# Two-layer graph network on one core: first loads, idle-time transposes, and the order of the first ten and last nine turns

**Profile.** The page is one execution under the profiler, slowest core; times in us unless marked ns, Lnnn a source line. Parts: engine busy times, 40 slices in busy tenths (PEclk is TensorE's granted clock), DMA queues, the critical chain, the costliest instruction groups (busy, mean ns, idle before and its releaser), DMA issues. The chain is left out here.

```text
span 2241.6 us, 78295 instructions
## 1 busy us (share of the span) xinstructions
PE 2211.5 (99%) x29492; PEld 2120.6 (95%) x29492; DVE 1836.9 (82%) x6993; ACT 1934.4 (86%) x6478; POOL 1544.8 (69%) x1613
## 2 busy tenths in 40 slices
...
## 3 DMA queue, kind: packets, MB, share of 16 engines
q1 hardware_dynamic: 93632, 71.73, 10.5%
...
## 5 line engine op out<-in xcount | busy, mean ns | idle before, releaser
L881 POOL TENSOR_TENSOR probs<-probs,rinv 128x512 f32<-128x512 f32 x512 | 562.3, 1119 | 363.6 <-DVE rinv L737 363.6
L599 ACT ACTIVATE probs<-probs,negmax 128x128 f32<-128x128 f32 x2048 | 794.6, 394 | 7.8 <-DVE negmax L723 4.0
L599 ACT ACTIVATION_READ_ACCUMULATOR probs<-probs,negmax 128x1 f32 x2048 | 394.1, 192 | 0.0
L809 DVE TENSOR_TENSOR hT_low<-hidden,hT_high 128x512 fp32r<-128x512 f32 x256 | 267.7, 1047 | 42.0 <-ACT hT_high L640 41.9
L533 PE MATMUL ring_ps<-w_high,hT_high 128*128 128x256 f32 x1024 | 294.4, 288 | 1.2 <-DVE hT_low L809 1.2
L395 PE MATMUL ring_ps<-inT_C_high,w_high 128*128 128x256 f32 x1024 | 289.6, 283 | 0.6 <-DVE inT_C_low L694 0.6
L533 PE MATMUL ring_ps<-w_low,hT_high 128*128 128x256 f32 x1024 | 283.5, 277 | 0.0
L533 PE MATMUL ring_ps<-w_high,hT_low 128*128 128x256 f32 x1024 | 283.4, 277 | 0.0
L395 PE MATMUL ring_ps<-inT_C_low,w_high 128*128 128x256 f32 x1024 | 283.3, 277 | 0.0
L395 PE MATMUL ring_ps<-inT_C_high,w_low 128*128 128x256 f32 x1024 | 283.1, 276 | 0.0
L469 PE MATMUL ring_ps<-ident,probs 128*128 128x128 f32 x2048 | 269.6, 276 | 0.2
...
## 6 DMA issues: line engine op xcount, KB each, us to landing
...
out_dram<-x SPq DMA_DIRECT2D x128, 128.0 KB, 1.8
...
```

Of the source, the lines that this page charges most:

```text
L599: e = act.activation(probs[:, u, h, :], probs[:, u, h, :], ACT.Exp, bias=negmax[:, u, h:h + 1], scale=-1.0, accum_out=sums[:, u, h:h + 1])
L809: dve.tensor_tensor(hT[1][:, 2 * f:2 * f + 2, :], hidden[:, f % 2, :, :], hT[0][:, 2 * f:2 * f + 2, :], ALU.subtract).then_inc(s_h_low, 1)
L881: pool.tensor_tensor(probs[:, u, hs, :], probs[:, u, hs, :], rinv[:, u, hs].unsqueeze(2).to_broadcast([P, HR, P]), ALU.mult).then_inc(s_pr ...
```

**Old kernel.**

| what | us |
|---|---|
| median of three runs | 2246.26 |
| the profiled execution | 2243.45 |
| its span, as the profile has it | 2241.6 |
| PE (TensorE) busy | 2211.5 (99%) |
| ACT (ScalarE) busy | 1934.4 (86%) |
| DVE (VectorE) busy | 1836.9 (82%) |
| POOL (GpSimd) busy | 1544.8 (69%) |
| PE busy from 400 to 1800 us | 1400.00 |
| PE busy in the last 92 us (2150 to 2242) | 81.11 |

**Task.**

```python
# layer one, x (128, 128, 256), adj (128, 128, 128) of 0 and 1
q, k, v = x @ Wq.T + bq, x @ Wk.T + bk, x @ Wv.T + bv        # then 8 heads of 32
pros = softmax(where(adj == 0, -16384.0, q @ k.T))
z = v
for _ in range(4):
    z = 0.9 * (pros @ z) + 0.1 * v
x = layernorm(x + z) * gamma + beta
# layer two
nx = layernorm(x) * ln1_g + ln1_b
q, k, v = nx @ wq + bq, nx @ wk + bk, nx @ wv + bv
bias = where(adj > 0, 0.1 * adj * adj, -inf)
x1 = x + softmax(q @ k.T / sqrt(32) + bias) @ v @ wo + bo
n2 = layernorm(x1) * ln2_g + ln2_b
out = x1 + gelu(n2 @ w1 + b1) @ w2 + b2
```

**Patch.** ScalarE now issues the load of layer one's query weight ahead of all else, and SyncE no longer does. The columns of the two norms of layer two (`h1_col`, `g1_col`, `h2_col`, `g2_col`), which ScalarE issued first, are issued by SyncE with the weights that they belong to. TensorE runs 24 transposes of the unit matrix into the bank that the scores use later, before it waits for the first input. HEAD and TAIL have new orders of the same steps; of the two lists only the first lines of each are shown, with the line of the head that now holds `LB.0`. In the new head SyncE's entries come as `laA.0 laB.0 Lo.0 Lu.0 laA.1 lt.1 LB.0 ...`, before they came as `LB.0 laB.0 laA.0 Lo.0 Lu.0 laA.1 lt.1 ...`.

```diff
--- before.py
+++ after.py
@@ -24,6 +24,7 @@
 T = GB * P
 RING = 4
 HOPS = 4
+WARM = 24
 ALPHA = 0.1
 KEEP = 1.0 - ALPHA
 EPS = 1e-5
@@ -48,64 +49,64 @@
 
 HEAD_TURNS = 10
 HEAD = """
-xs.0 LB.0 Wq.0 eb.0 qA.0 mA00.0 msA.0 kA.0 mA01.0 vA.0 mA10.0 mA11.0 Wk.0 Wu1.0 eA00.0 xs.1 msA.1 wA0.0 sA.0 wA1.0
-laB.0 eA01.0 eA10.0 xs.2 eA11.0 rA0.0 msB.0 qA.1 kA.1 rA1.0 vA.1 Wo.0 pA00.0 xv.0 Wd1.0 pA01.0 pA10.0 pA11.0 mA00.1
...
+laA.0 laB.0 xs.0 eb.0 mA00.0 qA.0 kA.0 mA01.0 msA.0 Wu1.0 mA10.0 Wo.0 eA00.0 vA.0 eA01.0 eA10.0 mA11.0 lt.0 sA.0 rA0.0
+xs.1 eA11.0 msA.1 kA.1 vA.1 rA1.0 wA0.0 pA00.0 wA1.0 Wq.0 qA.1 xv.0 pA01.0 pA10.0 xs.2 Wd3.0 pA11.0 sA.1 wA0.1 mA00.1
+mA01.1 Wd2.0 mA10.1 z0.0 Lo.0 msA.2 eA00.1 wA1.1 eA01.1 h0.0 eA10.1 mA11.1 xv.1 z1.0 eA11.1 Lu.0 rA0.1 qA.2 h1.0 kA.2
+rA1.1 z2.0 Wd0.0 pA00.1 pA01.1 h2.0 pA10.1 laA.1 msB.0 pA11.1 Wu0.0 i0.0 z3.0 z0.1 h3.0 h0.1 lt.1 y0.0 mA00.2 Wd1.0
...
+mA10.3 wB1.0 wA0.3 mA11.3 eb.2 eA10.3 pB11.0 h2.2 pB01.0 eA11.3 pA00.3 xv.3 LB.0 mB00.1 sB.1 mB01.1 rA1.3 msA.4 mB10.1
...
+xv.8 eb.6 eB11.5 tB.6 i0.7 mA10.8 rA0.8 eA00.8 rB1.5 d1.3 msA.9 eA01.8 z1.7 b1.6 pB00.5 mA11.8 n2.4 laB.8
 """
 TAIL_TURNS = 9
 TAIL = """
-vA.5 pB10.8 eA10.5 i2.8 kB.7 g.6 msB.6 h1.6 qB.7 i1.6 wB0.7 pB01.8 pB11.8 eA11.5 rA1.5 z2.6 sB.7 pA00.5 h2.6 pA01.5
-tC.9 pA10.5 mB00.7 z3.6 pv.8 mB01.7 wB1.7 wA0.4 b2.8 pA11.5 h3.6 eB00.7 xs.3 mB10.7 wA1.4 i0.5 b1.6 vB.7 i2.7 g.5
...
+eA10.5 qB.7 i2.8 vA.5 g.6 h1.6 eA11.5 pB10.8 pB01.8 kB.7 pB11.8 i1.6 z2.6 lx.4 rA1.5 sB.7 mB00.7 pA00.5 mB01.7 pA10.5
+eB00.7 h2.6 pA01.5 msB.6 pA11.5 pv.8 z3.6 mB10.7 lt.3 z0.5 tC.9 wB0.7 h3.6 o.8 eb.6 laA.3 lt.2 eB01.7 h0.5 eB10.7 y0.6
...
@@ -322,14 +323,18 @@
                 sp.dma_start(t[:, :], w.partition_broadcast(P)).then_inc(s_in[signal], 16)
 
             sp.dma_start(xT_sb[:, :, :], xT_v[0]).then_inc(s_xT, 16)
-            for n, w in (("q", WqT), ("k", WkT), ("v", WvT)):
+            for n, w in (("k", WkT), ("v", WvT)):
                 weight(rawA[n][:, :, :], w, "A" + n)
 
             def load_proj(name, g):
+                column(h1_col, ln1_b, "B")
+                column(g1_col, ln1_g, "B")
                 for n, w in (("q", wq), ("k", wk), ("v", wv)):
                     weight(rawB[n], w, "B")
 
             def load_up(name, g):
+                column(h2_col, ln2_b, "up")
+                column(g2_col, ln2_g, "up")
                 weight(w1_raw, w1, "up")
 
             def load_wo(name, g):
@@ -378,6 +383,9 @@
         @block.tensor
         def _(pe):
             pe.wait_ge(s_const, 1)
+
+            for n in range(WARM):
+                pe.transpose(score_ps[:, n % HR, 0:P], ident[:, :], ident[:, :])
 
             def take(name, g):
 
@@ -540,9 +548,9 @@
 
         @block.scalar
         def _(act):
-            for t, w, signal in ((colA["q"], bq, "colA"), (colA["k"], bk, "colA"), (h1_col, ln1_b, "B"), (g1_col, ln1_g, "B"),
-                                 (h2_col, ln2_b, "up"), (g2_col, ln2_g, "up")):
-                act.dma_start(t[:, :], w.rearrange("(c p) -> p c", p=P), allow_slow_non_contiguous=True).then_inc(s_in[signal], 16)
+            act.dma_start(rawA["q"][:, :, :], WqT.rearrange("(c p) n -> p c n", p=P)).then_inc(s_in["Aq"], 16)
+            for t, w in ((colA["q"], bq), (colA["k"], bk)):
+                act.dma_start(t[:, :], w.rearrange("(c p) -> p c", p=P), allow_slow_non_contiguous=True).then_inc(s_in["colA"], 16)
             act.dma_start(bvA_row[:, :], bv.partition_broadcast(P)).then_inc(s_in["bvA"], 16)
             for n in "qkv":
                 act.wait_ge(s_in["A" + n], 16)
```

More of the change, by code:

```diff
@@ L50 @@
 HEAD = """
-xs.0 LB.0 Wq.0 eb.0 qA.0 mA00.0 msA.0 kA.0 mA01.0 vA.0 mA10.0 mA11.0 Wk.0 Wu1.0 eA00.0 xs.1 msA.1 wA0.0 sA.0 wA1.0
-laB.0 eA01.0 eA10.0 xs.2 eA11.0 rA0.0 msB.0 qA.1 kA.1 rA1.0 vA.1 Wo.0 pA00.0 xv.0 Wd1.0 pA01.0 pA10.0 pA11.0 mA00.1
-sA.1 z0.0 wA0.1 mA01.1 eA00.1 h0.0 eA01.1 laA.0 kA.2 mA10.1 z1.0 mA11.1 eA10.1 lt.0 Lo.0 eA11.1 qA.2 wA1.1 h1.0 z2.0
-pA00.1 Wd3.0 rA0.1 rA1.1 h2.0 pA01.1 pA10.1 z3.0 msA.2 pA11.1 xv.1 h3.0 z0.1 y0.0 sA.2 h0.1 i0.0 n0.0 mA00.2 mA01.2
-mA10.2 Wd0.0 g.0 Wu0.0 Lu.0 Wd2.0 laA.1 mA11.2 y1.0 vA.2 rA0.2 z1.1 h1.1 n1.0 eA00.2 i1.0 eA01.2 rA1.2 eA10.2 eA11.2
@@ new lines @@
+xs.1 eA11.0 msA.1 kA.1 vA.1 rA1.0 wA0.0 pA00.0 wA1.0 Wq.0 qA.1 xv.0 pA01.0 pA10.0 xs.2 Wd3.0 pA11.0 sA.1 wA0.1 mA00.1
+mA01.1 Wd2.0 mA10.1 z0.0 Lo.0 msA.2 eA00.1 wA1.1 eA01.1 h0.0 eA10.1 mA11.1 xv.1 z1.0 eA11.1 Lu.0 rA0.1 qA.2 h1.0 kA.2
+rA1.1 z2.0 Wd0.0 pA00.1 pA01.1 h2.0 pA10.1 laA.1 msB.0 pA11.1 Wu0.0 i0.0 z3.0 z0.1 h3.0 h0.1 lt.1 y0.0 mA00.2 Wd1.0
+mA01.2 sA.2 z1.1 n0.0 mA10.2 g.0 eA00.2 Wk.0 b1.0 eA01.2 eA10.2 mA11.2 vA.2 h1.1 eA11.2 y1.0 rA1.2 Wf.0 rA0.2 i1.0
+z2.1 n1.0 wA1.2 h2.1 wA0.2 Wv.0 pA10.2 tB.0 msA.3 pA11.2 z3.1 pA00.2 pA01.2 h3.1 xs.3 qB.0 i0.1 y0.1 eb.1 n0.1 mB00.0
@@ new lines @@
+mB01.0 kB.0 qA.3 mB10.0 sB.0 z0.2 eB00.0 mB11.0 y1.1 g.1 eB10.0 kA.3 vA.3 h0.2 msB.1 eB11.0 i1.1 n1.1 vB.0 eB01.0
+mA00.3 xs.4 rB0.0 sA.3 z1.2 tB.1 eA00.3 mA01.3 kA.4 h1.2 rB1.0 xv.2 eA01.3 kB.1 qB.1 wB0.0 z2.2 pB00.0 rA0.3 pB10.0
+mA10.3 wB1.0 wA0.3 mA11.3 eb.2 eA10.3 pB11.0 h2.2 pB01.0 eA11.3 pA00.3 xv.3 LB.0 mB00.1 sB.1 mB01.1 rA1.3 msA.4 mB10.1
+Ld.0 wA1.3 z3.2 pv.0 lx.0 i0.2 eB00.1 pA01.3 h3.2 qA.4 pA10.3 eB10.1 y0.2 xs.5 b1.1 g.2 pA11.3 lt.2 mB11.1 wB1.1 vA.4
+eB01.1 i1.2 o.0 n0.2 mA00.4 z0.3 wB0.1 i2.0 sA.4 eB11.1 Lr.0 h0.3 wA0.4 eA00.4 rB1.1 mA01.4 rB0.1 msB.2 vB.1 y1.2 z1.3
@@ new lines @@
+kA.5 wA1.4 laA.2 eA01.4 h1.3 mA10.4 n1.2 b2.0 qA.5 lt.3 z2.3 pB10.1 rA0.4 pB11.1 pB00.1 xs.6 h2.3 i0.3 b1.2 y2.0 msA.5
+g.3 tB.2 vA.5 mA11.4 wB0.2 n2.0 eA10.4 z3.3 i1.3 i2.1 wB1.2 pB01.1 rA1.4 eA11.4 kB.2 qB.2 h3.3 y0.3 tC.0 pv.1 msB.3
+mB00.2 Lc.0 sB.2 mB01.2 pA00.4 pA10.4 pA11.4 xv.4 eB00.2 mB10.2 eB01.2 wA0.5 eB10.2 pA01.4 msA.6 o.1 y2.1 wA1.5 vB.2
+n0.3 mB11.2 u0.0 z0.4 u1.0 b2.1 i0.4 rB0.2 u2.0 xs.7 lx.1 c0.0 h0.4 u3.0 sA.5 c1.0 mA00.5 z1.4 pB00.2 eb.3 c3.0 y1.3
+b1.3 laA.3 eB11.2 c2.0 mA01.5 qA.6 h1.4 kA.6 n1.3 mA10.5 laB.1 lx.2 eA00.5 rB1.2 g.4 wB1.3 mA11.5 d0.0 tB.3 lt.4
@@ new lines @@
+eA01.5 laB.2 laA.4 n2.1 z2.4 i1.4 i2.2 pB01.2 pB10.2 xv.5 rA0.5 qB.3 h2.4 kB.3 pB11.2 tC.1 eA10.5 wB0.3 mB00.3 wA0.6
+mB01.3 z3.4 pv.2 eA11.5 mB10.3 sB.3 pA00.5 rA1.5 d1.0 eB00.3 eB10.3 vA.6 h3.4 wA1.6 pA10.5 msB.4 i0.5 eB11.3 mB11.3
+lx.3 y0.4 pA01.5 rB1.3 eB01.3 o.2 pA11.5 u0.1 u1.1 u2.1 lt.5 n0.4 c0.1 mA00.6 vB.3 msA.7 c1.1 sA.6 z0.5 mA01.6 kA.7
+i2.3 lt.6 y1.4 h0.5 b1.4 rB0.3 c2.1 laA.5 lx.4 u3.1 n1.4 c3.1 y2.2 mA10.6 qA.7 pB10.3 xs.8 pB11.3 z1.5 mA11.6 n2.2
+tB.4 rA0.6 eA00.6 d0.1 eA01.6 h1.5 laA.6 d1.1 eA10.6 rA1.6 g.5 eA11.6 qB.4 b2.2 kB.4 pB00.3 z2.5 i1.5 pB01.3 pA00.6
@@ new lines @@
+pA01.6 h2.5 eb.4 pA10.6 tC.2 pA11.6 sB.4 wB0.4 mB00.4 z3.5 mB01.4 laB.3 pv.3 eB00.4 lt.7 z0.6 eB10.4 h3.5 mB10.4 y0.5
+vA.7 eB01.4 o.3 y2.3 mB11.4 lx.5 n0.5 wB1.4 h0.6 u0.2 msB.5 u1.2 u2.2 wA0.7 c0.2 c1.2 laB.4 sA.7 mA00.7 c2.2 z1.6
+mA01.7 u3.2 c3.2 eB11.4 y1.5 xv.6 rB0.4 wA1.7 vB.4 kA.8 h1.6 n1.5 eA00.7 st.0 d0.2 laA.7 eb.5 rB1.4 mA10.7 z2.6 pB00.4
+pB01.4 laB.5 n2.3 lt.8 tB.5 d1.2 eA01.7 lx.6 rA0.7 pB10.4 h2.6 mA11.7 b2.3 eA10.7 pB11.4 st.1 xv.7 rA1.7 eA11.7 laA.8
+qB.5 kB.5 st.2 i0.6 tC.3 z3.6 pv.4 msA.8 mB00.5 b1.5 sB.5 lx.7 i2.4 laB.6 lt.9 g.6 h3.6 laA.9 y0.6 mB01.5 pA00.7
@@ L80 @@
+eB00.5 i1.6 qA.8 pA10.7 st.3 o.4 pA11.7 y2.4 n0.6 mB10.5 eB01.5 mB11.5 u0.3 wB0.5 msB.6 laB.7 u1.3 u2.3 wA0.8 wB1.5
+c0.3 pA01.7 c1.3 wA1.8 u3.3 y1.6 c2.3 sA.8 c3.3 z0.7 vB.5 n1.6 lx.8 rB0.5 mA00.8 mA01.8 h0.7 d0.3 xs.9 b2.4 eB10.5
+xv.8 eb.6 eB11.5 tB.6 i0.7 mA10.8 rA0.8 eA00.8 rB1.5 d1.3 msA.9 eA01.8 z1.7 b1.6 pB00.5 mA11.8 n2.4 laB.8
 """
@@ L82 @@
 TAIL = """
-vA.5 pB10.8 eA10.5 i2.8 kB.7 g.6 msB.6 h1.6 qB.7 i1.6 wB0.7 pB01.8 pB11.8 eA11.5 rA1.5 z2.6 sB.7 pA00.5 h2.6 pA01.5
-tC.9 pA10.5 mB00.7 z3.6 pv.8 mB01.7 wB1.7 wA0.4 b2.8 pA11.5 h3.6 eB00.7 xs.3 mB10.7 wA1.4 i0.5 b1.6 vB.7 i2.7 g.5
-eB01.7 y0.6 u0.9 o.8 rB0.7 u1.9 c0.9 y2.8 msA.3 laA.3 msB.5 st.9 eb.6 u2.9 c1.9 i1.5 qA.4 n0.6 u3.9 z0.5 mB11.7 xv.4
-c2.9 lt.3 xs.2 vA.4 eB10.7 c3.9 kA.4 y1.6 h0.5 d0.9 n1.6 wB0.6 eB11.7 mA00.4 wB1.6 mA01.4 z1.5 sA.4 tB.6 b2.7 wA0.3
-pB00.7 eA00.4 lt.2 h1.5 rB1.7 eA01.4 lx.4 d1.9 z2.5 rA0.4 n2.8 mA10.4 pB10.7 qB.6 h2.5 pB11.7 pB01.7 eA10.4 tC.8 kB.6
@@ L88 @@
[L88 to L107, removed]
@@ L108 @@
-c3.1 d0.1 d1.1 st.1
+eA10.5 qB.7 i2.8 vA.5 g.6 h1.6 eA11.5 pB10.8 pB01.8 kB.7 pB11.8 i1.6 z2.6 lx.4 rA1.5 sB.7 mB00.7 pA00.5 mB01.7 pA10.5
+eB00.7 h2.6 pA01.5 msB.6 pA11.5 pv.8 z3.6 mB10.7 lt.3 z0.5 tC.9 wB0.7 h3.6 o.8 eb.6 laA.3 lt.2 eB01.7 h0.5 eB10.7 y0.6
+y2.8 mB11.7 qA.4 n0.6 u0.9 kA.4 c0.9 xv.4 c1.9 u1.9 mA00.4 wB1.7 y1.6 u2.9 wA0.4 c2.9 sA.4 wA1.4 z1.5 u3.9 eA00.4 vA.4
+c3.9 eB11.7 n1.6 b2.8 h1.5 mA01.4 xs.3 i0.5 rB0.7 vB.7 eA01.4 d0.9 msA.3 mA10.4 rA0.4 rB1.7 tB.6 mA11.4 b1.6 d1.9 i2.7
@@ new lines @@
+g.5 eA10.4 pB00.7 eA11.4 kB.6 n2.8 st.9 wB0.6 qB.6 pB01.7 rA1.4 z2.5 sB.6 mB00.6 pA00.4 i1.5 h2.5 pA10.4 pB10.7 xs.2
+mB01.6 pB11.7 pA11.4 pA01.4 eB00.6 mB10.6 z3.5 pv.7 z0.4 tC.8 eB10.6 mB11.6 vB.6 qA.3 h3.5 y0.5 o.7 y2.7 h0.4 n0.5
```

(13 more changed lines are left out.)

7 lines of the change are left out of this document (added).

**Predicted.** The prediction took TensorE to bound the kernel, so only its losses at the two ends could come back: about 7 us from the head and 1 us from the tail, giving 2238.5 us, between 2232.5 and 2244.

**After the run.** The kernel needs nearly the same time, 0.19% less.

The kernel took 2242.26 us (median of 13 runs, 2238.78 to 2247.12) against 2246.26 us before (13 runs beside it, 2244.04 to 2248.74): 4.0 us less. The ratio is 0.9981, with a 95% interval of 0.9972 to 0.9989, so the gain lies between 2.5 and 6.3 us. In a later measurement the same kernel took 2237.66 against 2243.88 us, ratio 0.9968 (0.9957 to 0.9979). The traced execution of the change was the slowest of the 13, 2247.12 us, so the spans of the two traces (2241.6 and 2245.3 us) can't be compared as they stand, but stretches of them can.

A forecast was written before the change was run, and what follows sets the result against it.

The forecast's parts named there:

- the forecast for the head: Start of the kernel: earlier start, transposes, second input's wait and clock together save about 7 us.
- TensorE is the bound, so only the two ends can give time: Whole kernel: TensorE busy 2211.5 of 2241.6 us, no idle time in the middle turns; only losses at the ends can return.
- The first projection starts near 6.4 us, 1.4 us earlier: Head: four DMA issues instead of seven and the query weight first on its own queue start TensorE 1.4 us earlier.
- The transposes save 1.2 us: Head: 24 transposes fill idle time, so the first matmuls meet an engine already at work; about 1.2 us saved.
- The second input comes earlier and gives 2.5 us back: Head: with three projection weights now behind its load, some 2.5 of TensorE's 3.7 us wait come back.
- The norm columns' issue on SyncE stays hidden: Head: the moved norm columns cost SyncE some 2 us of issue, expected to stay hidden.
- 1.5 us from the clock at 20 to 25 us, and 0.5 us for the chance at 50 us: Head: perhaps 1.5 us from the 0.57 clock after the wait; 0.5 us for the chance that the 50 us dip goes.
- The tail gives 1 us, as the last chain can't be shortened: Last 12 us: 8.44 us of TensorE work, the rest mostly the last feed-forward's chain; new order counted at 1 us.

**Why the prediction was right in its direction, too high for the head and too low for the tail.**

The main cause of the gain is less waiting of TensorE at both ends. In one later measurement of several kernels side by side, the new order of the last nine turns, put alone into the kernel before, made it 3.1 us faster (ratio 0.9986, interval 0.9977 to 0.9994). The new start and head with the old tail made it 4.1 us faster (3.1 to 7.6 us), and the whole change 6.2 us (4.7 to 9.6 us).

The tail is the firmest part. From the 55th unit on, every trace with the new tail takes 256.9 to 257.4 us and every one with the old tail 259.9 to 260.1 us. Here and below the clock is set aside, which means that half the time at half clock is taken off. The size of the start and head is less firm. One trace of each kernel shows 1.3 to 2.0 us of them, clock aside (the sixth unit's feed-forward is read out at 299.2 to 299.6 us instead of 300.8 and 301.6 us). The mean times and mean granted clocks of all runs leave 3.6 us. What the traces miss stays open.

The clock worked against the change. Its mean over 13 and 7 runs was 0.9959 and 0.9963, against 0.9968 in 27 runs of the kernel before, which is 1.2 to 2.1 us of a run. In all four traces with the new head and the new tail TensorE is at half clock for 3.4 us between 2179 and 2192 us, which costs 1.7 us; no trace with only one of the two has that, though the new start alone has such a stretch at 2206 us. In the first measurement the change took 4.0 us off, not 6.2. Why these two differ is not known, as the kernel before has no clock on record there.

The prediction said 7.8 us less, 7 of it from the head and 1 from the tail. 2242.26 us lies inside the range of 2232.5 to 2244 us, but near its upper end, and there partly by luck: the forecast for the head was some 3 us too high, and that for the tail 2 us too low.

- *TensorE is the bound, so only the two ends can give time.* Right as to the mechanism. The middle itself wasn't constant, though: the same 49 units took 1671.5 to 1676.5 us in eight traces, 1676.5 and 1673.8 us in two traces of the changed kernel, with TensorE idle for at most 0.3 us and its clock at full speed throughout. Why is not known. A saving of 4 us is no larger than what one run may lose there.
- *The first projection starts near 6.4 us, 1.4 us earlier.* Mis-sized: it started at 7.29 us, 0.5 us earlier, and at 6.7 to 6.9 us in five other traces with the new start. The table load moved from 5.04 to 2.81 us as expected, and the query's high part began at 4.91 instead of 6.33 us. But VectorE's low part took 1.57 us instead of 0.69 us, since it now ran at the same time as GpSimd's split of the input (5.33 to 6.60 us). In all six traces with the new start it ended 0.55 us after GpSimd's split. The Trainium skill, SBUF — State Buffer, section on who interferes with whom, says that VectorE and GpSimd share one pair of ports, which an instruction holds exclusively. The trace agrees: 1.57 us beside GpSimd, 0.69 us alone.
- *The transposes save 1.2 us.* Right at the start: 1.46 instead of 2.7 us for the first 12 matmuls. Without them the changed kernel's sixth unit ended 0.9 to 1.3 us later, clock aside, though two traces with the same head already differ by 0.8 us.
- *The second input comes earlier and gives 2.5 us back.* This is the step of the head that failed. The input was ready at 15.5 instead of 18.5 us, 3.0 us earlier, but TensorE also came to it 2.1 us earlier, so its wait only fell by 0.9 us, from 3.7 to 2.8 us. The prediction booked the early start and a wait shorter by 2.5 us both, which needs an input about 5 us earlier. Then a new wait came: right behind it TensorE waits 3.3 us for the first normalised probabilities. These depend on the maxima, 16 exponentials of 0.39 us each and GpSimd, and GpSimd began to normalise at 20.79 instead of 21.30 us. ScalarE read out the first hop (the first application of the probabilities) at 30.13 us, against 29.57 us before. A second trace of the same kernel splits this otherwise: 4.3 us for the second input, 0.3 us for the probabilities, the first hop at 28.05 us. Weight splits stood among the maxima. With them moved behind, GpSimd began at 21.22 us, as it then waited 3.3 us for reciprocals that stood behind the splits. So moving these steps alone didn't bring the first hop forward, and which steps would is not known.
- *The norm columns' issue on SyncE stays hidden.* Only with the new order. With the old orders the new start made TensorE's wait for the second input 5.7 instead of 3.7 us, and the kernel took 2244.62 against 2243.88 us: nothing gained, though it also lost about 3 us more to the clock (0.9954 in the mean of its 12 runs, against 0.9968). The new head needs no layer-two projection weights ahead of the second input. That this is what frees the gain is likely, but no run changed it alone.
- *1.5 us from the clock at 20 to 25 us, and 0.5 us for the chance at 50 us.* Wrong in the traced run: the granted clock was 0.58 and 0.58 there, against 0.57 and 0.58. The clock was not the same in every run: in the first 70 us five traces of the new head lost 5.2, 5.2, 6.8, 10.2 and 10.2 us to it, three traces of the old head 8.6 us each. Over whole runs the change lost more to it than the kernel before, as said above.
- *The tail gives 1 us, as the last chain can't be shortened.* The size failed, not the argument: the last 12 us have nearly the same work (8.87 us of it instead of 8.44). The 3.0 us came from the 240 us ahead of them; over the whole 260 us TensorE's idle time fell from 13.1 to 10.9 us, and a wait of 1.6 us for the feed-forward's high part and one of 0.9 us for the scores' issue are gone. The prediction looked at the last 12 us alone and took them for the tail.
